# High parts of the split inputs first, waits by token tile, a shorter head root and a shorter rotary on GpSimd

## The diff under test

- `gate_proj` (first expert of a run), `logits`, `project` and `out_proj` issue all products with the high part of the normed input first, and wait for the low part only ahead of the products that read it.
- The scaling in the layernorm signals each token tile; each transpose waits for its own tile. The statistics of the second tile are waited for apart, and the addition of epsilon moves from GpSimd to VectorE. `collect` takes its wait for the previous expert's sum by tile.
- The head root has 7 dependent steps instead of 9: one first-order step and one step of higher order, with new constants (the gain takes one of them).
- The rotary's three products are each taken over both token tiles in one GpSimd instruction (three instead of six), and their sum is a VectorE instruction, `rotated`.
- `scores` and `mix` wait once for what the later units of a group already have.
- The planner's offsets `LEAD` are replaced by `TURN`, the place of every step on its engine; the order of steps on all engines is new.

```diff
-RSQRT_MAGIC, NEWTON = 0x5F3759DF, 3
+RSQRT_MAGIC = 0x5F1FFFF9
+ROOT_K, ROOT_C = 0.703952253, 2.38924456
+ROOT_A, ROOT_B, ROOT_F = 10 / 3 / ROOT_K ** 2, 5 / ROOT_K ** 4, 0.375 * ROOT_K ** 5
+ROOT_STEPS = 7
...
-PATIENCE = 0.049
...
-LEAD = {
-    "collect": "904 6293 3795 2964 5173 3037 5965 7419 5510 -1719 -5609 -1222 199 -323 1655 -6335 -208 -4471 5909 3420 "
...
+TURN = {
+    "collect": "27 44 45 46 47 48 54 56 58 78 99 100 101 110 113 117 119 120 246 247 249 254 255 270 271 274 279 281 284 "
...
-            if doing[e] or k[0] in BANKED and not unheld:
+            if turn[k] != len(order[e]) or k[0] in BANKED and not unheld:
                 continue
             t = max(t, free[e], shared_port_free(e, parts[k][0][1]))
             found[e].append((max(t, min(unheld)) if k[0] in BANKED else t, k))
         picks = []
         for e in (V, G, T, S):
             if found[e]:
-                soon = min(t for t, k in found[e]) + PATIENCE
-                picks.append(max((x for x in found[e] if x[0] <= soon), key=lambda x: way[x[1]] + ahead[x[1]] - x[0]))
+                picks.append(found[e][0])
         t, k = min(picks, key=lambda x: x[0])
         e = engine_of[k]
...
                 p = l % 2
                 pool.wait_ge(stats_done, l + 1)
-                self_.done(g.tensor_scalar(rstd[:, p], mv[:, p, :, 1], LN_EPS, None, ALU.add))
                 g.tensor_tensor(rstd[:, p], rstd[:, p], minus_half[:], ALU.pow).then_inc(rstd_done, 1)
...
                 pool.wait_ge(qkv_done, b + 1)
                 if b:
                     pool.wait_ge(scaled, b)
-                one = lambda a, n: a.rearrange("p (a d) -> p a d", a=1).broadcast_to((P, NH, n))
-                for j in range(SUB):
-                    q = qkv[:, j, 0:QK].rearrange("p (h d) -> p h d", h=NH)
-                    g.tensor_tensor(ra[:, j], q, one(cc[:, j, :], HD), ALU.mult)
-                    g.tensor_tensor(rb[:, j, :, 0:HALF], q[:, :, HALF:HD], one(ss[:, j, 0:HALF], HALF), ALU.mult)
-                    ins = g.tensor_tensor(rb[:, j, :, HALF:HD], q[:, :, 0:HALF], one(ss[:, j, HALF:HD], HALF), ALU.mult)
-                self_.done(ins)
-                flat = lambda a: a[:].rearrange("p j h d -> p (j h d)")
-                g.tensor_tensor(flat(ra), flat(ra), flat(rb), ALU.add).then_inc(turned, 1)
+                q = qkv[:, :, 0:QK].rearrange("p j (h d) -> p j h d", h=NH)
+                each = lambda a, n: a.rearrange("p j (a d) -> p j a d", a=1).broadcast_to((P, SUB, NH, n))
+                g.tensor_tensor(rb[:, :, :, 0:HALF], q[:, :, :, HALF:HD], each(ss[:, :, 0:HALF], HALF), ALU.mult)
+                g.tensor_tensor(rb[:, :, :, HALF:HD], q[:, :, :, 0:HALF], each(ss[:, :, HALF:HD], HALF), ALU.mult)
+                ins = g.tensor_tensor(ra[:], q, each(cc[:], HD), ALU.mult)
+                ins.then_inc(turned, 1)
...
                     bank_used(dve, *(("down_proj", (b + 1) * NE - 1) if l < 2 * BATCH else ("out_proj", b)))
                 for j in range(SUB):
-                    ins = v.bn_stats(st[:, p, j, :], x_sb[:, b, j, :])
-                made["stats", l] = self_.mark(ins)
+                    made["stats", l, j] = self_.mark(v.bn_stats(st[:, p, j, :], x_sb[:, b, j, :]))
 
             def moments(l):
                 p = l % 2
-                self_.after(made["stats", l])
-                for j in range(SUB):
+                for j in range(SUB):
+                    self_.after(made["stats", l, j])
                     ins = v.bn_aggr(mv[:, p, j, :], st[:, p, j, :])
-                ins.then_inc(stats_done, 1)
+                self_.done(ins)
+                v.tensor_scalar(rstd[:, p], mv[:, p, :, 1], LN_EPS, None, ALU.add).then_inc(stats_done, 1)
 
             def normed(l):
...
                 for j in range(SUB):
-                    ins = v.tensor_scalar(xn[:, p, j, :], x_sb[:, b, j, :], mv[:, p, j, 0:1], rstd[:, p, j:j + 1],
-                                          ALU.subtract, ALU.mult)
-                ins.then_inc(xn_done, 1)
+                    v.tensor_scalar(xn[:, p, j, :], x_sb[:, b, j, :], mv[:, p, j, 0:1], rstd[:, p, j:j + 1],
+                                    ALU.subtract, ALU.mult).then_inc(xn_done, 1)
...
                 dve.wait_ge(down_done, c + 1)
                 if e != E:
                     self_.after(made["weights", f])
-                if n:
+                if n == 1:
                     bank_used(dve, "down_proj", c - 1)
+                elif n:
+                    self_.after(made["collect", c - 1])
                 elif f >= BATCH:
...
                 for j in range(SUB):
                     share = w_tok[:, f, j, e:e + 1]
+                    if n > 1 and j == 1:
+                        bank_used(dve, "down_proj", c - 1)
                     ins = v.scalar_tensor_tensor(out=x_sb[:, b, j, :], in0=down_of(c, j), scalar=share,
                                                  in1=x_sb[:, b, j, :], op0=ALU.mult, op1=ALU.add)
                     if c == RUNS * NE - 1 and j == 0:
                         ins.then_inc(tile_done, 1)
+                    elif j == 0:
+                        made["collect", c] = self_.mark(ins)
                 read_bank(ins, "down_proj", c)
...
-                    v.tensor_scalar(half_a[:], ms[:], -0.5 / HD, -0.5 * RMS_EPS, ALU.mult, ALU.add)
+                    v.tensor_scalar(less_a[:], ms[:], -1.0 / HD, -RMS_EPS, ALU.mult, ALU.add)
                     ins = v.tensor_scalar(mt[:], ms[:], 1.0 / HD, RMS_EPS, ALU.mult, ALU.add)
                 else:
                     ins = v.tensor_scalar(bits(mr), bits(mt), -0.5, RSQRT_MAGIC, ALU.mult, ALU.add)
...
             def newton(b, k):
                 self_.after(made["newton", b, k - 1] if k else made["guess", b, 1])
-                if k % 3 == 0:
+                if k in (0, 3):
                     ins = v.tensor_tensor(mt[:], mr[:], mr[:], ALU.mult)
-                elif k % 3 == 1:
-                    if k == 3 * NEWTON - 2:
+                elif k in (1, 4):
+                    if k == 4:
                         dve.wait_ge(gain_made, 1)
                         v.tensor_tensor(mr[:], mr[:], gain[:], ALU.mult)
-                    ins = v.tensor_tensor(mt[:], mt[:], half_a[:], ALU.mult)
+                    ins = v.tensor_tensor(mt[:], mt[:], less_a[:], ALU.mult)
+                elif k == 5:
+                    ins = v.scalar_tensor_tensor(out=mt[:], in0=mt[:], scalar=ROOT_A, in1=mt[:], op0=ALU.add, op1=ALU.mult)
                 else:
-                    ins = v.scalar_tensor_tensor(out=mr[:], in0=mt[:], scalar=1.5, in1=mr[:], op0=ALU.add, op1=ALU.mult)
+                    ins = v.scalar_tensor_tensor(out=mr[:], in0=mt[:], scalar=ROOT_C if k == 2 else ROOT_B, in1=mr[:],
+                                                 op0=ALU.add, op1=ALU.mult)
                 made["newton", b, k] = self_.mark(ins)
 
+            def rotated(b):
+
+                dve.wait_ge(turned, b + 1)
+                flat = lambda a: a[:].rearrange("p j h d -> p (j h d)")
+                made["rotated", b] = self_.mark(v.tensor_tensor(flat(ra), flat(ra), flat(rb), ALU.add))
+
             def scale_heads(b):
 
-                dve.wait_ge(turned, b + 1)
-                self_.after(made["newton", b, 3 * NEWTON - 1])
+                self_.after(max(made["rotated", b], made["newton", b, ROOT_STEPS - 1]))
                 if b:
                     dve.wait_ge(stacked, 2 * b)
                 for j in range(SUB):
...
             def turn_x(l):
-                pe.wait_ge(xn_done, l + 1)
                 bank_free(pe, "turn_x", l)
                 for j in range(SUB):
+                    pe.wait_ge(xn_done, SUB * l + j + 1)
                     ins = t_.transpose(ps_of("turn_x", l)[:, j * P:(j + 1) * P], xn[:, l % 2, j, :], ident)
                 ins.then_inc(xT_done, 1)
...
             def gate_proj(c):
                 f, b, n, e = halves(c)
+                l = f if f < BATCH else BATCH + f
                 if n == 0:
-                    bank_used(pe, "turn_x", f if f < BATCH else BATCH + f)
+                    pe.wait_ge(xhi_done, l + 1)
                 if f == 0:
                     pe.wait_ge(w_lo_done, n + 2 if n else 1)
                 bank_free(pe, "gate_proj", c)
-                for h in range(2):
-                    k = slice(h * P, (h + 1) * P)
-                    ins = product(ps_of("gate_proj", c)[:, h * SEQ:(h + 1) * SEQ], w_hi[:, e, 0, k], w_lo[:, e, 0, k], x_hi[:, b, :], x_lo[:, b, :])
+                side = [(ps_of("gate_proj", c)[:, h * SEQ:(h + 1) * SEQ], slice(h * P, (h + 1) * P)) for h in range(2)]
+                for h, (o, k) in enumerate(side):
+                    t_.matmul(o, w_hi[:, e, 0, k], x_hi[:, b, :], start=h == 0, stop=False)
+                    t_.matmul(o, w_lo[:, e, 0, k], x_hi[:, b, :], start=False, stop=False)
+                if n == 0:
+                    bank_used(pe, "turn_x", l)
+                for h, (o, k) in enumerate(side):
```

(92 more changed lines are left out.)

## The program it belongs to

```python
x = x + 0.5 * ffn(layernorm(x))     # x: 16 x 256 x 128
x = x + attention(layernorm(x))
x = x + 0.5 * ffn(layernorm(x))     # the same weights again

def ffn(x):                         # 8 experts, the best 2 weighted, and a shared one
    scores = softmax(x @ gate_w)
    topk_w, topk_idx = top_k(scores, 2)
    topk_w = topk_w / (sum(topk_w) + 1e-20)
    for e in range(8):
        y = y + w_per_expert[:, e:e+1] * ((silu(x @ w_gate[e]) * (x @ w_up[e])) @ w_down[e])
    return y + (silu(x @ ws_gate) * (x @ ws_up)) @ ws_down

def attention(x):                   # 16 query heads, 4 key/value heads, head size 8
    q, k, v = x @ Wq.T, x @ Wk.T, (x @ Wv.T) * sigmoid(x @ Wg.T)
    q, k = rotary(rms_norm(q)) * q_gain, rotary(rms_norm(k))
    a1 = causal_softmax(q1 k1 / sqrt(4)) @ v1    # each head in two halves of 4
    a2 = causal_softmax(q2 k2 / sqrt(4)) @ v2
    return concat(a1 - lam * a2, a1 + lam * a2) @ Wo.T
```

## Where the time went without the edit

| | |
|---|---|
| time, median of 3 | 148.9 us (148.86 to 148.9) |
| profiled execution, its own time | 148.95 us |
| its span, core shown | 146.8 us (cores 146.2 to 146.8) |
| TensorE busy (slowest core's page) | 138.0 us, 94% |
| VectorE busy | 117.1 us, 80% |
| ScalarE busy | 81.2 us, 55% |
| GpSimd busy | 27.4 us, 19% |
| granted TensorE clock | full in all 40 slices |

### Profiler output for the unedited kernel

One profiled execution on the slowest core, in us unless ns is written; L12 is line 12 of the kernel. 1 busy time (PEld: TensorE's weight loads), 2 busy tenths in 40 slices (PEclk: granted clock), 3 DMA queues, 4 the chain that ended last, 5 costly groups with the idle time before them and its releaser, 6 DMA issues.

```text
span 146.4 us, 3360 instructions; the slowest of 8 cores (146.2 to 146.8 us)
## 1 busy us (share of the span) xinstructions
PE 138.0 (94%) x1146; PEld 122.6 (84%) x1146; DVE 117.1 (80%) x383; ACT 81.2 (55%) x160; POOL 27.4 (19%) x101
## 2 busy tenths in 40 slices
PE   5898999999999997797998999999999999999992
PEld 4598999999999986566667686666999999999991
DVE  1558999887989999999919998619997895698373
ACT  4349990415603646888999998986242354210400
POOL 3785691002440000536000000200000200000000
PEclk9999999999999999999999999999999999999999
DMA  3799800000000000000000000000000000100001
GB/s 70 182 277 303 261 8 2 0 4 0 0 4 2 2 0 0 0 4 0 0 4 0 0 2 4 0 0 4 0 0 0 7 0 0 40 2 0 0 0 36
DMA packets 4144, 4.48 MB, mean 31 GB/s; under 512 B 544, under 2 KB 3104, under 8 KB 4128
## 3 DMA queue, kind: packets, MB, share of 16 engines
q1 hardware_dynamic: 4128, 4.27, 10.3%
HBM read 4.01 MB, written 0.26 MB: 29 GB/s over the span
## 4 chain that ended last, share of the span: by engine, by line
PE 82%; DVE 5%; DMA 4%; ACT 3%; SPq 2%; issue 1%; DVEq 0%
PE bank L1321 20%; PE bank L1265 12%; PE bank L1267 11%; PE bank L1266 11%; PE bank L1420 5%; DMA w_raw<-in_experts_dram 4%; DVE mx L1173 3%; PE bank L1403 3%; PE bank L1407 3%; PE bank L1423 2%; PE bank L1390 2%; PE bank L1404 2%; PE bank L1358 2%; PE bank L1382 2%; ACT probs L877 1%
## 5 line engine op out<-in xcount | busy, mean ns | idle before, releaser
L1265 PE MATMUL bank<-x_hi,w_hi 128*128 128x256 f32 x144 | 41.9, 291 | 0.4 <-DVE x_lo L972 0.4
L1267 PE MATMUL bank<-x_lo,w_hi 128*128 128x256 f32 x144 | 40.3, 280 | 0.0
L1266 PE MATMUL bank<-x_hi,w_lo 128*128 128x256 f32 x144 | 40.2, 279 | 0.0
L1321 PE MATMUL bank<-w_raw,hid 128*128 128x128 f32 x288 | 35.4, 276 | 0.5 <-DVE hid L1068 0.5
L1321 PEld LDWEIGHTS bank<-w_raw,hid 128*128 128x128 f32 x288 | 33.7, 192 | 0.7 <-DVE hid L1068 0.6
L824 ACT ACTIVATE act_g<-bank 128x512 f32<-128x512 f32 x27 | 16.1, 601 | 27.8 <-PE bank L1267 27.1
L1265 PEld LDWEIGHTS bank<-x_hi,w_hi 128*128 128x128 f32 x144 | 27.2, 189 | 1.3 <-DVE x_lo L972 0.8
L1173 DVE TENSOR_REDUCE mx<-bank 128x4 f32<-128x512 f32 (+1 forms) x40 | 25.6, 678 | 3.2 <-PE bank L1382 3.1
L1266 PEld LDWEIGHTS bank<-x_hi,w_lo 128*128 128x128 f32 x144 | 27.2, 189 | 0.0
L1267 PEld LDWEIGHTS bank<-x_lo,w_hi 128*128 128x128 f32 x144 | 27.2, 189 | 0.0
L1068 DVE TENSOR_TENSOR hid<-act_g,bank 128x512 f32<-128x512 f32 x36 | 24.1, 680 | 2.8 <-PE bank L1267 1.3
(11 more groups left out here) (155 smaller groups left out, 214.1 us busy)
## 6 DMA issues: line engine op xcount, KB each, us to landing
w_raw<-in_experts_dram SPq DMA_DIRECT2D x8, 256.0 KB, 6.7
w_raw<-in_experts_dram SPq DMA_DIRECT2D x11, 128.0 KB, 6.4
x_sb<-in_x_dram SPq DMA_DIRECT2D x2, 128.0 KB, 3.6
wa_raw<-in_att_w_dram SPq DMA_DIRECT2D x1, 176.0 KB, 6.4
out_dram<-x_sb SPq DMA_DIRECT2D x1, 128.0 KB, 3.4
out_dram<-x_sb SPq DMA_DIRECT2D x2, 64.0 KB, 1.6
small<-in_small_dram SPq DMA_DIRECT2D x1, 28.0 KB, 3.8
```

The costliest lines, as they stand in the source:

```text
L1265: t_.matmul(o, a_hi, m_hi, start=start, stop=False)
L1266: t_.matmul(o, a_lo, m_hi, start=False, stop=False)
L1267: return t_.matmul(o, a_hi, m_lo, start=False, stop=stop)
L1321: ins = t_.matmul(down_of(c, j), hid[:, c % 4, tokens], w_raw[:, e, 2, h * P:(h + 1) * P], start=h == 0, stop=h == 1)
```

## Measured

The kernel now needs 2.9% less time.

| | before | after |
|---|---|---|
| time, median | 148.88 us (148.53 to 148.9, 4 runs) | 144.57 us (144.39 to 144.75, 4 runs) |
| ratio, 95% interval | | 0.9711 (0.969 to 0.9732) |
| profiled execution, its own time | 148.95 us | 144.75 us |
| span of its slowest core | 146.8 us | 143.0 us |
| TensorE busy, core 7 | 138.5 us, 94% | 136.9 us, 96% |

Core 7 is the slowest of both profiled executions. The busy times in the table of before further up (138.0, 117.1, 27.4 us) are those of core 3, whose span is 146.4 us and not the 146.8 us that stand above them.

What follows compares the result with a forecast made beforehand. TensorE, busy nearly throughout, was taken to set the end, so only idle time could come back. Savings of 0.2 + 0.1 + 0.3 + 0.4 = 1.0 us took 148.9 to 147.9 us, between 146.9 and 149.0 us.

Steps and rivals of the forecast that it cites:

- the sum itself: Whole kernel: separately estimated savings of 0.2, 0.1, 0.3 and 0.4 us add up to 1.0 us.
- the layernorm chains: GpSimd's 0.22 us addition becomes a VectorE instruction about as long; with tile-wise signals 0.1 us, only near attention.
- the head root: Attention heads: two steps less and no GpSimd sum take about 0.9 us off a sequence's chain; 0.3 us counted, second sequence.
- the order and the single waits: Attention, 60 to 74 us: new order and single waits recover 0.4 us of TensorE's 1.97 us idle.
- the first sequence's chain is hidden under FFN work: First sequence's head chain: other work covers it, so shortening it was counted as no gain.
- The bound on the idle time: TensorE: every product stays, so only idle time can come back; 0.4 us counted of 1.97 us in attention.
- The early start: First layernorm: high parts first let TensorE start about 0.4 us before 6.99 us; 0.2 us counted, as weight DMA bounds what follows.
- GpSimd's hold on VectorE: Head root: a VectorE step taking 0.20 us elsewhere took 0.90 us beside GpSimd's 0.86 us sum, which the change removes there.
- The warning that the wide product may hold VectorE up: Rotary on GpSimd: its remaining products may stall VectorE again; part of the case for about 149.4 us.
- The way to a slower kernel: VectorE, full in attention, gets rotary sum and epsilon; stalls and order gaps give about 149.4 us; 10% for slower by over 0.2%.

## Review

### Why the prediction was wrong

The sign was right and the size was not: 1.0 us was forecast, 4.3 us were measured, and 144.57 us lie outside the range from 146.9 to 149.0 us.

**The step that failed is the sum itself.** It priced each instruction change where the old order put it, and the new order apart, and added: 0.2 for the start, 0.1 for the layernorm chains, 0.3 for the head root, 0.4 us for the order and the single waits. Priced like this the parts do give next to nothing: the new instructions in the old order took 149.4 us (ratio 1.0011), the old instructions in the new order 149.98 us (1.0052), while both together are at 0.9711. **The main cause of the 4.3 us is the two together: an order laid on all engines for the faster chains, and the chains that keep to it.** From 60 to 74 us, in attention, TensorE was idle for 1.97 us before and 0.08 us after; with the new instructions in the old order it was 1.62 us, with the old ones in the new order 2.07 us. Inside the new order the same parts are worth 1.9 us (root and rotary), 1.3 us (high parts first) and 0.5 us (waits by tile, with the epsilon on VectorE), each measured by undoing it alone and by the ratio to the kernel before; the spans of cores at full clock say 1.8, 1.4 and 1.1 us. Some 0.3 to 0.4 of the 4.3 us are of another kind: they lie between the slowest core's span and the time, and come with the new instructions in either order.

**That the first sequence's chain is hidden under FFN work** was true of the old placement and misleading. There the root's steps stood between expert sums and hidden products, and 8.1 us went by from the projection's copy to the scaling (38.4 to 46.5). In the new order it is 5.0 us, the first scores come 4.2 us earlier, and ScalarE has 16.85 instead of 11.81 us of work in the stretch from 20 to 50 us. Most of that is order: with the old root in the new order it is 5.9 us. And the early start alone gives nothing: with all old instructions in the new order the first maximum starts 3.3 us earlier than before and ScalarE has 16.35 us of work from 20 to 50 us, yet TensorE then waits 0.9 us for transposes, 0.9 us at the second projection and 1.0 us for a transpose of maxima, and the time is 149.98 us. That the later chains keep up with the early start is what the new instructions add.

**The bound on the idle time was read too low.** The prediction counted 0.4 us for the order and the single waits, out of the 1.97 us that TensorE is idle from 60 to 74 us. Nearly all of that went, and more: TensorE's named waits after the start fell by 2.5 us, and further gaps were inside what the page calls busy, since a matmul counts 0.28 us there while the next can start 0.12 us after it. The idle time to look at was the whole 8.3 us of the core, start included, and even that is no strict bound, as the busy time of the same matmuls fell by 1.6 us.

**The early start** was forecast to give 0.2 us. In the trace it did not happen: the first product starts at 8.64 instead of 6.99 us, as the identity is built later. What this costs was not measured by itself. It seems little: TensorE had issued 14 matmuls fewer by 10 us, but only 3 fewer by 25 us (159 against 162), since the kernel before stood still in between (busy 9.39 of the 10 us from 15 to 25, against 10.00 after).

**The layernorm chains** were forecast at 0.1 us. Undoing the waits by tile and the epsilon cost 0.5 to 1.1 us, and undoing the early high parts 1.3 to 1.4 us, 0.6 us of it at one place, the projection of the second sequence. At that place TensorE has no other work ahead of the projection in its order, so what the layernorm chain loses is lost to TensorE.

**GpSimd's hold on VectorE** was read rightly, and its price too low. The root step of 0.90 us beside GpSimd's sum became one of 0.20 us. The prediction took 0.9 us off the chain for this and for two steps less; its own rows give 0.70 us and twice 0.24 us from step to step, 1.2 us, and it then counted 0.3 us. With the old root and rotary put back into the new order it was not a root step that was held up but a step on the first sequence's maxima, 0.84 instead of 0.17 us, and TensorE waited 1.02 us behind it. The warning that the wide product may hold VectorE up came true only in the old order (a step of 0.74 us beside it); in the new one VectorE does work that reads PSUM during most of that product. The rotary on GpSimd takes 1.7 us instead of 3.2, and the sum on VectorE 0.48 us, near the estimated 0.4.

**The way to a slower kernel**, by more work and more hold-ups on VectorE, did not come: its busy time is 116.5 instead of 117.7 us.

What stays open is which moves of the order matter. Only one was tried, in the old order: the root steps in a row on VectorE. It gave 0.2%, with an interval that reaches none, because TensorE's transposes of keys and queries stayed at 48.3 us (48.6 us before the change).

### What to carry to other kernels

When the order of work is fixed when a kernel is built, the price of a shorter chain is not read from the place where it stands now: first ask which instruction on the next engine takes its result, and whether that can move too. Change instructions and order together, and measure both alone; here either alone gave nothing in time (149.4 and 149.98 us) and both gave 4.3 us. On a pipelined TensorE, count starts and not only idle time, since gaps under a matmul's own duration are shown as busy.

### What was not expected of the hardware

Cores that run the same program do not all keep the full clock. With the new instructions in the old order, each of 9 executions had one to five cores with a mean granted clock under 0.995; those cores had a median span of 147.5 us, the others 146.3 us, and the slowest core sets the time. In the profiled execution the clock of core 0 fell between 61 and 62 us, in attention, and that of core 1 did not. Both had been idle alike before (TensorE busy 3.99 and 3.98 of 5 us from 55 to 60, and 0.28 us each from 60 to 61). Core 0 and then core 1:

```profile
60.00:65.00 5.00, 4.29 (x21) 3.89 (x21) 5.00 (x13) 3.29 (x8) 0.57 (x4) 0.66 0.00 0
```

```profile
60.00:65.00 5.00, 4.29 (x33) 3.01 (x35) 5.00 (x14) 4.25 (x11) 1.00 (x5) 1.00 0.02 3
```

The same busy time holds 21 matmuls at a mean clock of 0.66, a mix of 1.2 and 2.4 GHz (0.50, that is 1.2 GHz, from 62 to 64 us), and 33 at full clock. The Trainium skill, page "TensorE: Matmul & The Clock Gate", section "What's actually happening", says that the clock depends on how busy TensorE has been recently; the rows agree in part. The fall comes right after the stretch in which TensorE was busy least (3.99 us, against 4.09 us or more in the other stretches of 5 us from 50 to 80), but core 1 had the same stretch and kept its clock, and so did all cores of the kernel after, busy 3.99 to 4.01 us from 55 to 60. What decides between them is not shown. The kernel before has a core with such a mean clock in 13 of 28 executions, the kernel after in none of 4. So part of what idle time costs in such a stretch can come through the clock. In the two kernels that have only half of the change every execution had such a core, and they are no faster by time, although their cores at full clock are 0.1 and 0.3 us faster than those of before.
